# Attention rows split into fp16 halves in their row layout and transposed by DMA instead of TensorE

**Profile.** The page is one execution under the profiler, slowest core; times in us unless marked ns, Lnnn a source line. Parts: engine busy times, 40 slices in busy tenths (PEclk is TensorE's granted clock), DMA queues, the critical chain, the costliest instruction groups (busy, mean ns, idle before and its releaser), DMA issues.

```text
span 626.0 us, 8386 instructions
## 1 busy us (share of the span) xinstructions
PE 568.3 (91%) x2705; PEld 273.4 (44%) x2705; DVE 491.2 (78%) x1805; ACT 258.4 (41%) x443; POOL 138.4 (22%) x95
## 2 busy tenths in 40 slices
PE   1779999979999979899999999999989999998991
PEld 1433344535445535434444445444445444454550
DVE  6787888778897555546999882996789999969885
ACT  3738952544555456363122136346553000013420
POOL 0002220000510494000054332100102311119231
PEclk9699999989999979799999999999999999997997
DMA  8020100000500431100000000002030000000031
GB/s 256 6 94 1 68 1 2 1 2 5 197 2 1 134 133 46 34 1 1 0 2 0 2 2 1 1 1 68 1 112 1 1 2 1 1 1 1 2 134 43
DMA packets 9538, 21.23 MB, mean 34 GB/s; under 512 B 1768, under 2 KB 1768, under 8 KB 9488
## 3 DMA queue, kind: packets, MB, share of 16 engines
q1 hardware_dynamic: 9488, 20.65, 9.6%
HBM read 17.88 MB, written 2.77 MB: 33 GB/s over the span
## 4 chain that ended last, share of the span: by engine, by line
PE 34%; DVE 19%; DVEq 2%; issue 2%; ACT 1%; POOL 0%; ACTq 0%; POOLq 0%
PE bank L1378 10%; PE bank L1379 9%; PE bank L1380 9%; DVE work L884 5%; DVE ust L1217 2%; DVEq L1290 2%; DVE work L889 2%; PE turns L1512 1%; PE lg L1449 1%; PE lg L1447 1%; DVE tops L1247 1%; DVE mx L1158 1%; DVE work L1251 1%; PE bank L1467 1%; PE turns L1392 1%
## 5 line engine op out<-in xcount | busy, mean ns | idle before, releaser
L651 POOL TENSOR_TENSOR feat<-feat,copy 128x512 f32<-128x512 f32 x22 | 35.4, 1607 | 168.5 <-ACTq L688 168.5
L686 ACT ACTIVATE copy<-bank,rinv 128x512 f32<-128x512 f32 x22 | 15.1, 687 | 112.8 <-PE bank L1380 112.8
L1378 PE MATMUL bank<-feat,attT 128*128 128x512 f16 (+3 forms) x121 | 47.4, 392 | 0.0
L1379 PE MATMUL bank<-feat,attT 128*128 128x512 f16 (+3 forms) x121 | 47.1, 389 | 0.0
L1380 PE MATMUL bank<-feat,attT 128*128 128x512 f16 (+3 forms) x121 | 46.9, 387 | 0.0
L1378 PE MATMUL bank<-rhs,attT 128*128 128x512 f16 (+3 forms) x121 | 46.7, 386 | 0.0
L1379 PE MATMUL bank<-rhs,attT 128*128 128x512 f16 (+3 forms) x121 | 46.6, 385 | 0.0
L1380 PE MATMUL bank<-rhs,attT 128*128 128x512 f16 (+3 forms) x121 | 46.4, 383 | 0.0
L1378 PE MATMUL bank<-mix,adj 128*128 128x512 f16 (+3 forms) x121 | 45.9, 379 | 0.0
L1378 PE MATMUL bank<-rhs,adj 128*128 128x512 f16 (+3 forms) x121 | 45.9, 379 | 0.0
L1380 PE MATMUL bank<-rhs,adj 128*128 128x512 f16 (+3 forms) x121 | 45.8, 379 | 0.0
(11 more groups left out here) (296 smaller groups left out, 1315.5 us busy)
## 6 DMA issues: line engine op xcount, KB each, us to landing
prob<-adj_t SPq DMA_DIRECT2D x10, 677.0 KB, 5.9
ust<-u SPq DMA_DIRECT2D x4, 1024.0 KB, 5.6
out<-feat SPq DMA_DIRECT2D x10, 256.0 KB
rhs<-x SPq DMA_DIRECT2D x2, 1024.0 KB, 6.6
ua<-x SPq DMA_DIRECT2D x4, 256.0 KB, 3.4
kq<-x SPq DMA_DIRECT2D x4, 256.0 KB, 4.8
rhs<-x SPq DMA_DIRECT2D x1, 512.0 KB
prob<-x SPq DMA_DIRECT2D x2, 256.0 KB, 4.0
```

Source lines behind the costliest of these rows:

```text
L651: nc.gpsimd.tensor_tensor(out=feat[:, t, :], in0=feat[:, t, :], in1=copy32[:, n % RING, :], op=ALU.add).then_inc(split, 1)
L686: did(nc.scalar.activation(copy32[:, n % RING, :], src, ACT.Copy, scale=scale))
L1378: nc.tensor.matmul(dst, l_hi, r_hi, start=first, stop=False)
L1379: nc.tensor.matmul(dst, l_hi, r_lo, start=False, stop=False)
```

**Old kernel.**

| | before |
|---|---|
| median of 3 runs, us | 628.19 (624.38 to 630.14) |
| the profiled execution, us | 628.11 |
| its span in the trace, us | 626.0 |
| TensorE (PE) busy | 568.3 us, 91% |
| VectorE (DVE) busy | 491.2 us, 78% |
| ScalarE (ACT) busy | 258.4 us, 41% |
| GpSimd (POOL) busy | 138.4 us, 22% |
| mean granted TensorE clock | 0.963 |

**Computes.**

```python
def _adj_from_feats(Xa, W1, W2, W3):
    logits = (Xa @ W1) @ W2 @ (Xa @ W3).T
    order = jnp.argsort(-logits, axis=1)
    vals = jnp.take_along_axis(logits, order, axis=1)
    probs = jax.nn.softmax(vals, axis=1)
    csum = jnp.cumsum(probs, axis=1)
    k_i = jnp.sum(csum < P_TOP, axis=1) + 1          # entries kept in a row
    keep = jnp.arange(n)[None, :] < k_i[:, None]
    masked_sorted = jnp.where(keep, vals, -jnp.inf)
    masked = jnp.full_like(logits, -jnp.inf).at[rows, order].set(masked_sorted)
    return jax.nn.softmax(masked, axis=1)

h = jnp.maximum(_layernorm(x), 0.0)
S = adj + jnp.eye(n); R = S / jnp.clip(S.sum(axis=1, keepdims=True), 1e-12)
Z, Xf, Xa = 0, h, h
for s in range(2):
    A = _adj_from_feats(Xa, W1, W2, W3)
    Xf = R @ Xf
    Xa = A @ Xa
    Z = Z + (Xf @ U1s[s] + Xa @ U2s[s])
out = x + _layernorm(h + Z) * gamma + beta
```

**Modification.** Each trimmed row tile is now halved where it lies: ACT copies it to an fp16 tile (the high half), POOL subtracts that from the fp32 rows and writes the low half in fp16. SyncE (SP) then issues two DMA transposes from SBUF to SBUF, 128 rows x 1408 columns of fp16 each, into `attT`, high first and low when POOL is done. The transposes, the subtraction and the four groups of PSUM reads per tile by TensorE and ACT are gone. The exponentials carry the scale 4096, so that the halves need none. `ORDER` is rewritten for it: step 0 has two groups of tiles (5 and 6) in place of three (4, 4, 3), "first" comes before "into", the loading and splitting of the adjacency is spread over the attends of step 0 by hand, and in step 1 some of the "spread" tiles move. SP takes its loads, transposes and stores in the order of that list. The logits of a tile run their 128-row matmuls for all three column chunks first and then the 64-row ones.

```diff
-WIDE = 5
-GROUPS = [[[0, 1, 2, 3], [4, 5, 6, 7], [8, 9, 10]], [[0, 1, 2, 3], [4, 5], [6, 7, 8, 9, 10]]]
+WIDE = 6
+NEAR = 5
+GROUPS = [[[0, 1, 2, 3, 4], [5, 6, 7, 8, 9, 10]], [[0, 1, 2, 3], [4, 5], [6, 7, 8, 9, 10]]]
...
-def kept_tile(s, t, before=None, turned=None, extra=(), mid=()):
...
-def attend_alone(s, t, turned=None):
+def attended(s, t, turned=None):
...
+    V = [("first", t) for t in range(NT)]
+    F = [("feat", t) for t in range(NT)]
+    yield from [L(0, 0), T(0, 0)]
+    for t in range(1, 7):
+        yield from [L(0, t), T(0, t), E(0, t - 1), V[t - 1]]
+        if t == 4:
+            yield ("weights", 1)
+    yield E(0, 6)
+    yield ("guess", 0, 0)
+    yield from search(0, 0)
+    yield from [V[6], V[7], V[8], V[9], V[10]]
+    fill = list(halved([("into", t) for t in range(NT)]))
+    starts = [k for k, x in enumerate(fill) if x[0] == "into" and x[2] == 0] + [len(fill)]
 
     def J(a, e):
         return fill[starts[a]:starts[e]]
 
-    F = [("feat", t) for t in range(NT)]
-    yield from [L(0, 0), T(0, 0), L(0, 1), T(0, 1), F[0], E(0, 0)] + J(0, 1)
...
-    yield from [F[7], F[8], L(0, 8), E(0, 7)]
-    yield ("guess", 0, 0)
-    yield from search(0, 0)
-    yield from J(7, 8)
-    yield from [F[9], F[10]]
-    yield from J(8, 17)
-    yield from [("trim", 0, 0), T(0, 8), ("trim", 0, 1), ("trim", 0, 2), ("trim", 0, 3)]
-    yield from J(17, 19)
-    yield E(0, 8)
-    yield from J(19, 22)
-    yield from kept_tile(0, 0, extra=[L(0, 9)])
-    yield from [T(0, 9), E(0, 9)]
+    yield from F[0:2] + J(0, 1) + F[2:4] + J(1, 2) + F[4:6] + J(2, 3) + F[6:8] + J(3, 4) + F[8:10] + J(4, 5) + F[10:]
+    yield from trims(0)[0:2]
+    yield from [L(0, 7), T(0, 7)] + J(5, 7) + [L(0, 8), T(0, 8), C(0, 0)] + J(7, 8) + [E(0, 7)] + J(8, 9)
+    yield from [trims(0)[2], L(0, 9), T(0, 9), E(0, 8)] + J(9, 10) + [L(0, 10), T(0, 10), C(0, 1), E(0, 9)] + J(10, 11) + [E(0, 10)]
+    yield from [C(0, 2)] + trims(0)[3:]
     yield ("guess", 0, 1)
+    yield X(2)
     yield from search(0, 1)
-    yield ("weights", 2)
-    yield from kept_tile(0, 1, 0, mid=[L(0, 10)])
-    yield T(0, 10)
-    yield from trims(1)
-    yield from kept_tile(0, 2, 1, 0)
-    yield from kept_tile(0, 3, 2, 1)
-    yield E(0, 10)
-    yield from kept_tile(0, 4, 3, 2)
-    yield ("guess", 0, 2)
-    yield from search(0, 2)
-    yield from trims(2)
-    beside = {5: [2], 6: [3, 4], 7: [], 8: [0, 1, 5], 9: [6, 7], 10: [8, 9, 10]}
-    for t in range(5, NT):
-        yield from kept_tile(0, t, t - 1, t - 2)
-        for n in beside[t]:
-            yield ("adj", n)
-        if t == 8:
-            yield from [("qk", 1, 0), ("kq", 1, 0)]
-    yield from [("qk", 1, 1), ("kq", 1, 1)]
-    yield from attend_alone(0, 10, 9)
-    yield from [("rowsum",), ("turn", 10), ("low", "turn", 10), ("weights", 3)]
+    yield from A(0, 0)
+    yield from [C(0, 3), X(3)]
+    yield from A(0, 1, 0)
+    yield from [C(0, 4), X(4)]
+    yield from trims(1)[0:2]
+    yield from A(0, 2, 1)
+    yield from [I(2), G(2)]
+    yield from A(0, 3, 2)
+    yield from [C(0, 5), C(0, 6), X(0)]
+    yield from trims(1)[2:4] + [I(3), G(3), Y(3)]
+    yield from A(0, 4, 3)
+    yield from trims(1)[4:]
+    yield from [C(0, 7), X(1), I(4), G(4), Y(4)]
+    yield from A(0, 5, 4)
...
+    yield from A(0, 9, 8)
+    yield from [I(7), G(7), Y(7), X(10), I(8), G(8), Y(8), ("qk", 1, 1), ("kq", 1, 1)]
+    yield from A(0, 10, 9)
+    yield from [I(9), G(9), Y(9), I(10), G(10), Y(10)]
+    yield from [("turn", 10), ("low", "turn", 10), ("weights", 3)]
...
-    yield from [("cut", 1, 2), ("attend", 1, 1, 0), ("low", "cut", 1, 2), E(1, 9), K[4]]
-    yield from [("attend", 1, 1, 1), ("attend", 1, 1, 2), L(1, 10), T(1, 10), ("cut", 1, 3), ("attend", 1, 2, 0)]
-    yield from [("low", "cut", 1, 3), K[5], E(1, 10)]
+    yield from [E(1, 9), K[4]]
+    yield from A(1, 1)
+    yield from [C(1, 3), L(1, 10), T(1, 10)]
+    yield from [K[5], E(1, 10)]
     yield ("guess", 1, 2)
-    yield from [("attend", 1, 2, 1), ("attend", 1, 2, 2)]
-    yield from kept_tile(1, 4, 3)
-    yield from kept_tile(1, 5, 4)
-    yield from attend_alone(1, 5)
+    yield from A(1, 2)
+    yield C(1, 4)
+    yield from A(1, 3)
+    yield from [S[1], C(1, 5), S[2]]
+    yield from A(1, 4)
+    yield from A(1, 5)
+    yield from [("again", t) for t in range(NT)]
+    yield ("gamma_beta",)
     yield from search(1, 2)
-    yield from S[1:]
+    yield from S[3:6]
     yield ("residual", range(0, NT))
+    yield from S[6:9]
     yield from K[6:]
     yield ("norm", 0)
-    yield from kept_tile(1, 6)
-    yield from kept_tile(1, 7, 6)
-    yield from kept_tile(1, 8, 7)
+    yield from [C(1, 6), S[9], C(1, 7), S[10], C(1, 8)]
+    yield from A(1, 6)
+    yield C(1, 9)
+    yield from A(1, 7)
     yield ("norm", 1)
-    yield from kept_tile(1, 9, 8)
-    yield from kept_tile(1, 10, 9)
+    yield C(1, 10)
+    yield ("store", 0)
+    yield from A(1, 8)
+    yield from A(1, 9)
     yield ("norm", 2)
-    yield from attend_alone(1, 10)
-    yield ("norm", 3)
+    yield from A(1, 10)
+    yield from [("norm", 3), ("store", 1), ("store", 2), ("store", 3)]
...
+        def high_of(s, t):
+
+            r = CUTS[s, t] % 2
+            return high2[s][:, r * NT * P:(r + 1) * NT * P]
+
+        def low_of(s, t):
+
+            if s == 0 and t >= SLOTS:
+                return adj16[:, t, :, :].rearrange("p a n -> p (a n)")
+            if s == 1 and t in GROUPS[1][2] and place(1, t)[0] < SLOTS:
+                return xT[:, place(1, t)[0], :, :].rearrange("p a n -> p (a n)")
+            return rows_of(s, t).bitcast(FP16)
...
+        def turned(engine, s, t):
+
+            n = CUTS[s, t]
+            engine.wait_ge(high_turned[n % 2], 16 * (n // 2 + 1))
+            engine.wait_ge(low_turned[n % 2], 16 * (n // 2 + 1))
...
+            for o in ORDER:
+                if o[0] == "cut":
+                    s, t = o[1:]
+                    n = CUTS[s, t]
+                    r = n % 2
+                    if s == 0 and t == 0:
+                        sp.wait_ge(bank_full, BANK[("first", NT - 1)] + 1)
+                    elif s == 1 and t == 0:
+                        sp.wait_ge(bank_full, BANK[("base", NT - 1)] + 1)
+                    if n >= 2:
+                        k = n - 2
+                        sp.wait_ge(bank_full, BANK[("attend", k // NT, k % NT)] + 1)
+                    sp.wait_ge(cut_high, n + 1)
+                    sp.dma_start_transpose(attT[:, r, 0, :].rearrange("p (k r) -> p k r", k=NT),
+                                           high_of(s, t)[:, 0:NT * P]).then_inc(high_turned[r], 16)
+                    sp.wait_ge(cut_low, n + 1)
+                    sp.dma_start_transpose(attT[:, r, 1, :].rearrange("p (k r) -> p k r", k=NT),
+                                           low_of(s, t)[:, 0:NT * P]).then_inc(low_turned[r], 16)
+                elif o[0] == "load":
+                    n = o[1]
+                    if ADJS[n] < 3:
+                        turned(sp, 0, ADJS[n])
+                    else:
+                        sp.wait_ge(rows_summed, ADJS[n] - 2)
+                        sp.wait_ge(adj_lo, ADJS[n] - 2)
+                    adj_load(n)
...
+                elif o[0] == "cut":
+                    s, t = o[1:]
+                    pool.wait_ge(cut_high, CUTS[s, t] + 1)
+                    did(nc.gpsimd.tensor_tensor(out=low_of(s, t)[:, 0:N], in0=rows_of(s, t), in1=high_of(s, t)[:, 0:N],
+                                                op=ALU.subtract))
+                    settle()
+                    nc.gpsimd.memset(low_of(s, t)[:, N:NT * P], 0.0).then_inc(cut_low, 1)
...
                 elif o[0] == "cut":
                     s, t = o[1:]
-                    r = CUTS[o[1:]] % 2
-                    if s == 0 and t == 0:
-                        act.wait_ge(bank_full, BANK[("into", NT - 1)] + 1)
-                    if CUTS[o[1:]] >= 2:
-                        k = CUTS[o[1:]] - 2
-                        prev = ("attend", k // NT, k % NT)
-                        act.wait_ge(bank_full, BANK[prev] + 1)
-                    for b, blocks in enumerate(BLOCKS):
-                        n = TURN[o + (b,)]
-                        a, e = blocks[0] * P, (blocks[-1] + 1) * P
-                        act.wait_ge(turn_full, n + 1)
-                        high(o + (b,), attT[:, r, 0, a:e], turn[n % TURNS][:, 0:e - a], SC_P)
-                elif o[0] == "low" and o[1] == "cut":
-                    r = CUTS[o[2:]] % 2
-                    for b, blocks in enumerate(BLOCKS):
-                        n = TURN[o[1:] + (b,)]
-                        a, e = blocks[0] * P, (blocks[-1] + 1) * P
-                        low(o[1:] + (b,), attT[:, r, 1, a:e], turn[n % TURNS][:, 0:e - a], SC_P, turn_read_scalar)
+                    n = CUTS[s, t]
+                    act.wait_ge(kept_ready, n + 1)
+                    if n >= 2:
+                        act.wait_ge(cut_low, n - 1)
```

(171 more changed lines are left out.)

66 lines of the change are left out of this document (24 added, 42 removed).

**Outcome.** The edit cost 2.4% of the run time.

The changed kernel takes 641.47 us (median of 4 runs, 641.0 to 647.72) against 628.92 us for the kernel before, measured beside it. The ratio is 1.0237, 95% interval 1.0176 to 1.0298: slower, by 12.6 us between the medians and by about 15 us of 629 by the ratio.

The account below looks back on a forecast made before the run. TensorE was taken to bound step 0, step 1 to about 440 us and the last five attends, VectorE's last search the stretch between; 13 + 3 + 4 = 20 us off 628 gave 609 us, 8 times in 10 between 588 and 638.

Parts of the forecast that it names:

- 13 us off step 0: Step 0: 11 cuts worth 20 us and one search fewer, against the halving moved to GpSimd; 13 us kept.
- 3 us off the middle of step 1: Middle of step 1: two cuts removed from TensorE, worth 3.6 us, entered in the sum as 3 us.
- 4 us off the tail: Tail: four to five cuts of 1.8 us go, 8 us, but the first attend waits for copy, subtraction, transposes; 4 kept.
- left the last search as it was: Step 1, up to about 567 us: VectorE's last search bounds this stretch and stays unchanged.
- TensorE would be relieved of 40 us: All 22 tiles: TensorE loses 1.2 us of transposes and 0.6 us of subtraction per tile, 40 us over all.
- a transpose would take 3 to 4 us: New SBUF transposes: 352 KB each, estimated by size at 3 to 4 us from a 677 KB load's 5.9 us.
- The rival of the forecast: Tail: transposes take 6 us or more, a 12 us pair exceeds the 7.1 us attend; near 645 us (slower by over 1%: 0.21).
- a subtraction would take 3.9 us: GpSimd's halving: 512 columns into fp16 take 1.49 us, so about 3.9 us estimated for 1354 columns.
- TensorE's last five attends set its length: Tail of step 1: after VectorE's last search, up to about 567 us, the last five attends bound the end.

**Why the prediction was wrong.**

The main cause of the measured outcome: the change gives GpSimd 22 subtractions that read two SBUF operands and moves its eleven additions of beta from the tail (564 to 581 us of the span before) into VectorE's last search, and while GpSimd runs such an instruction VectorE's instructions with two SBUF operands stand still. VectorE's last search (with what lies between the row maximum of tile 9 and the first trim of the last group) is the chain of that part of step 1 and grew from 113.2 to 126.2 us. VectorE did not wait longer there, its instructions took longer: busy 117.1 us instead of 102.5, idle 9.2 instead of 10.7. With four of the subtractions and the additions of beta cut to 16 columns, and every transpose left in place, that stage took 110.3 us and the kernel took 1.0001 times the time of before (0.9968 to 1.0033). That accounts for the whole slowdown. The lower mean granted clock of TensorE (0.925 for 0.963) is not the cause: in that run it was 0.928.

The forecast took 13 us off step 0, 3 us off the middle of step 1 and 4 us off the tail (the last five attends), and left the last search as it was. By the stages of the two traces, step 0 became 1.1 us longer, the middle 1.1 us shorter, the last search 13.0 us longer, and the tail stayed the same. Point by point:

- That TensorE would be relieved of 40 us: right. Its busy time fell by 43.8 us (568.3 to 524.5).
- That a transpose would take 3 to 4 us: right, 3.6 to 3.8 us in the trace. The rival of the forecast, transposes of 6 us or more that hold up the tail and end near 645 us, did not happen; that the time came close to its figure is coincidence.
- That a subtraction would take 3.9 us: too much. Undisturbed it takes 2.6 us, and 4.1 us when it has to wait for VectorE.
- "The last search stays as it is, on VectorE": this is the step that failed. The subtractions were priced by GpSimd's own time, and what they do to VectorE meanwhile was put at nothing. A VectorE instruction of two columns went from 0.16 to 2.55 us beside a subtraction. Four of them cost this stage 8.7 us (run with those four narrow), the additions of beta 6.8 us (run with these narrow).
- "I keep 13 us" in step 0: the same step failed there. Step 0 ended 1.1 us later than before, and with all subtractions narrow 16.4 us earlier. In the second search three VectorE instructions that take 0.17 to 0.23 us undisturbed took 2.72, 2.54 and 2.71 us, each as long as the subtraction beside it. The remainder is shared between further stalls and the time that the subtraction itself takes between a trim and its transpose; no run divides the two. Of the order only one move was tested: with one attend moved ahead of ACT's copies step 0 ended 3.5 us earlier.
- The tail was to keep 4 us and kept none: it took 70.2 us in both kernels. The step that failed there is that TensorE's last five attends set its length. TensorE finished them in 38.3 us (582.67 to 621.01) instead of 42.8, but VectorE's trims and normalisation fill the tail one after the other (29.8 and 34.6 us before, 30.6 and 33.8 after), and before the change they had waited only 1.2 us for an attend's result.

With all 22 subtractions narrow the span fell from 626.0 to 607.2 us, 18.8 us where 20 were forecast (timed at 0.9762 of before, 0.9712 to 0.9813). That this is near the forecast is in part luck: the run leaves out the subtraction that the forecast had counted against the gain, step 0 gave 16.4 us and not 13, and the last search, with the additions of beta still in it, was 3.1 us longer than before. What it shows is the size of the mis-sized term: the subtractions cost 31.8 us of span (639.0 to 607.2), by stalls and by the time they take before a transpose together.

The Trainium skill, "SBUF — State Buffer", section "Who interferes with whom", states the mechanism: a VectorE instruction with two SBUF inputs contends with a GpSimd instruction that reads SBUF. By the "Summary: rules for kernel authors" of the same page of the Trainium skill, the second of the two to issue blocks until the first is done. The trace agrees in both directions (VectorE's 0.16 us became 2.55, GpSimd's 2.6 became 4.08). The Trainium skill's section "Who interferes with whom" also says that an instruction with at most one SBUF input, outside the two-port modes, does not contend; the match-replace that kept its 1.55 us beside a subtraction agrees. One row stands open: a one-operand instruction, the tensor-scalar of six columns, did wait (2.72 us), and no run here shows in which mode it ran.

**What to carry to other kernels.**

Before moving elementwise work to an idle GpSimd, look at what VectorE does at that moment: if VectorE's chain sets the end and its instructions read two SBUF operands, the moved work can cost a large part of its duration there, as if it had been put on VectorE (four subtractions, 12.0 us in all, cost the last search 8.7 us; four put into the kernel before, 12.4 us in all, cost it 4.7), and even an instruction of two columns waits for it. In a trace such a stall is no wait but a longer instruction; compare the duration of one small instruction before and after, and look for a GpSimd instruction that ends at the same moment. To price moved work, cut it to a few columns with all waits left in: here that showed 31.8 us of span.

**What was new of the hardware.**

An fp16 transpose of 128 x 1408 from SBUF to SBUF landed 3.7 us after its issue in the median (3.5 to 4.7 over all 44). The stall reaches more than tensor-tensor instructions: beside a GpSimd subtraction of 1354 columns a pair of scans of 32 columns (0.46 to 2.10 us), a predicated copy of 10 columns (0.18 to 2.45 us) and a one-operand tensor-scalar of 6 columns (0.23 to 2.72 us) waited too, while one of one column kept 0.14 us beside the same kind of subtraction.
